# Summing eight products per head on VectorE: three contiguous additions in place of one strided tensor_reduce

## The edit

The first addition folds the eight terms to four, in place in `z` (4 blocks of 256 values, 1024 per partition), the second four to two (512 values), and the third writes the last sum to `aT` (256 values). Each link waits for the addition before it. The layout of `z` and all else stay.

```diff
             def sum_terms(n, s):
 
                 dve.wait_ge(conv_used, n + 1)
-                V.tensor_reduce(aT[:, :, s * HC:(s + 1) * HC], z[:, :, :].rearrange("p l (t c) -> p l c t", t=8),
-                                AX.X, ALU.add).then_inc(head_summed, 1)
+                H4, H2, H1 = 4 * HC, 2 * HC, HC
+                link(V.tensor_tensor(z[:, :, 0:H4], z[:, :, 0:H4], z[:, :, H4:2 * H4], ALU.add))
+                link(V.tensor_tensor(z[:, :, 0:H2], z[:, :, 0:H2], z[:, :, H2:2 * H2], ALU.add))
+                V.tensor_tensor(aT[:, :, s * HC:(s + 1) * HC], z[:, :, 0:H1], z[:, :, H1:2 * H1], ALU.add)\
+                    .then_inc(head_summed, 1)
...
-LINKS = 67
+LINKS = 83
```

## The computation

```python
def _L0_xattn_ref(k, v, q, ssm_kernel, D, head_dim):      # k = v = ctx, q = layernorm(x); 8 x 256 x 512
    kv = einsum('bhil,bhjl->bijhl', k_, v_)                # 32 heads of 8 channels: 8 x 8 products
    y = irfft(rfft(kv, n=2*L) * rfft(ssm_kernel, n=2*L))[..., :L]   # causal long convolution
    out = y + kv * D
    out = einsum('bijhl,bhil->bjhl', out, q_)              # <- the sum over i, eight products
    ...
x = x + _L0_xattn_ref(ctx_2048, ctx_2048, _layernorm(x), L0_xattn_ssm_kernel, L0_xattn_D, 8)
# feed-forward block: 4-bit weights unpacked and scaled, silu(gate) * up, down, RMS norm
x = x + _L0_ffn_ref(_layernorm(x), ...)
```

## Where the time went without the edit

| what | value |
|---|---|
| time, median of 3 | 641.25 us |
| profiled execution: its time / its span | 642.39 us / 640.6 us |
| TensorE matmul busy | 536.8 us (84%) |
| VectorE busy | 507.1 us (79%) |
| ScalarE busy | 239.0 us (37%) |
| GpSimd busy | 180.5 us (28%) |
| the tensor_reduce of `sum_terms` | 118.7 us, 32 of 3708 ns |
| its share of the chain that ended last | 4% |

### One profiled run, no edit

How to read it: one execution, slowest core, us unless ns; L and a number is a source line. 1 busy time by engine, 2 the same in 40 slices (tenths; PEclk the granted TensorE clock), 3 DMA queues, 4 the chain that set the end, 5 groups by cost and what they waited for, 6 DMA issues and landing times.

```text
span 640.6 us, 8647 instructions
## 1 busy us (share of the span) xinstructions
PE 536.8 (84%) x3130; PEld 307.2 (48%) x3130; DVE 507.1 (79%) x917; ACT 239.0 (37%) x399; POOL 180.5 (28%) x117
## 2 busy tenths in 40 slices
PE   0645535632989999998899999998999999999995
PEld 0434324432555665554456655544556655444442
DVE  6999999999988988595799996958999969322222
ACT  2523554564683432125532312345232215222200
POOL 1573456334158774000233310003323100000000
PEclk9767787775899999999999999999999999999998
DMA  8200103000301010005211000051111001100001
GB/s 184 60 17 16 31 20 83 1 1 1 99 1 34 18 33 17 1 1 164 68 34 29 22 16 1 0 180 49 33 33 33 0 0 34 34 0 2 0 17 49
DMA packets 19498, 22.67 MB, mean 35 GB/s; under 512 B 4554, under 2 KB 13258, under 8 KB 19466
## 3 DMA queue, kind: packets, MB, share of 16 engines
q1 hardware_dynamic: 17162, 18.06, 10.6%
q10 hardware_dynamic: 2304, 4.20, 2.3%
HBM read 17.97 MB, written 4.28 MB: 35 GB/s over the span
## 4 chain that ended last, share of the span: by engine, by line
PE 58%; DVE 23%; issue 8%; ACT 4%; POOL 3%; DMA 3%; SPq 1%; ACTq 0%; DVEq 0%; POOLq 0%
PE psF L1010 27%; PE psF L1022 16%; PE psA L967 13%; DVE aT L526 4%; DVE xlT L606 4%; DVE hT L605 4%; DMA ct<-in_ctx_dram 3%; DVE hT L609 2%; DVE z L512 2%; POOL hT L360 1%; DVE small L451 1%; PE psA L986 1%; SPq L257 1%; PE psA L976 1%; ACT cn L752 1%
## 5 line engine op out<-in xcount | busy, mean ns | idle before, releaser
L1010 PE MATMUL psF<-xlT,wgu 128*128 128x512 f16 x1056 | 234.0, 380 | 0.0
L967 PE MATMUL psA<-kv,toe 128*128 128x288 f16 x960 | 143.7, 315 | 48.0 <-DVE z L519 33.4
L1010 PEld LDWEIGHTS psF<-xlT,wgu 128*128 128x128 f16 x1056 | 103.5, 98 | 119.6 <-issue 0.8
L967 PEld LDWEIGHTS psA<-kv,toe 128*128 128x128 f16 x960 | 101.4, 107 | 88.6 <-issue 48.9
L325 POOL TENSOR_TENSOR prod<-kT 128x1024 f32<-128x1024 f32 x32 | 76.8, 2399 | 224.3 <-ACT kT L734 129.8
L526 DVE TENSOR_REDUCE aT<-z 128x256 f32<-128x2048 f32 x32 | 118.7, 3708 | 0.3
L1022 PE MATMUL psF<-wd,hT 128*128 128x512 f16 x528 | 115.6, 379 | 0.0
L1022 PEld LDWEIGHTS psF<-wd,hT 128*128 128x128 f16 x528 | 51.5, 98 | 60.9
L734 ACT ACTIVATE hT<-sg 128x512 f16<-128x512 f32 x44 | 27.8, 631 | 94.8 <-DVE sg L616 94.8
L616 DVE SCALAR_TENSOR_TENSOR sg<-psF,cst,sg 128x512 f32<-128x512 f32 x44 | 32.7, 742 | 35.0 <-PE psF L1010 30.2
L734 ACT ACTIVATE kv<-prod 128x1152 f16<-128x1152 f32 x32 | 37.1, 1161 | 52.2 <-POOL prod L328 52.2
(11 more groups left out here) (114 smaller groups left out, 471.5 us busy)
## 6 DMA issues: line engine op xcount, KB each, us to landing
toe<-toe_scratch SPq DMA_DIRECT2D x32, 256.0 KB, 3.1
ct<-in_ctx_dram SPq DMA_DIRECT2D x16, 256.0 KB, 4.4
xt<-in_x_dram SPq DMA_DIRECT2D x16, 256.0 KB, 5.0
out_dram<-xt ACTq DMA_DIRECT2D x16, 256.0 KB, 2.9
xlT<-_ffn_gate_up_packed_dram SPq DMA_DIRECT2D x1, 704.0 KB, 9.1
packed_d<-n_L_ffn_down_packed_dram SPq DMA_DIRECT2D x1, 352.0 KB, 7.2
toe_scratch<-aT SPq DMA_DIRECT2D x1, 80.0 KB, 5.6
aT<-_L_xattn_ssm_kernel_dram SPq DMA_DIRECT2D x1, 64.0 KB, 1.8
```

The source lines that it names most:

```text
L967: last = T.matmul(psA[:, l, 0:NP_], toe[:, par, a, (l - m) * P:(l - m + 1) * P], kv[:, par, b, m * NP_:(m + 1) * NP_], start=(m == 0 and i ...
L1010: last = T.matmul(psF[:, 2 * par + which, :], wgu[:, a, k, c0:c0 + P], xlT[:, b, k, :], start=(k == 0 and i == 0), stop=(k == LB - 1 and i ...
```

## Timing with the edit

The edit cost 1.0% of the run time.

The changed kernel takes 648.11 us (median of 4 runs, 647.22 to 648.46) against 641.08 us (640.74 to 641.61) measured beside it: the ratio is 1.0105, 95% interval 1.0092 to 1.0118. It is 7 us slower.

What follows compares the result with a forecast made beforehand. TensorE was taken to bound groups 2 and 3 narrowly; group 0 looked VectorE-bound, but held up in a loop without the sum. Terms: 10 + 3 - 2 = +11 us, giving 652 us, between 638 and 659 us.

Steps and rivals of the forecast that it cites:

- The sum of an undisturbed head: The three additions by themselves: about 2.3 us by the slope of other two-input instructions, against 3.74 us for the reduction.
- Groups 2 and 3: Heads bound narrowly by TensorE: sum 4.8 us, head 0.9 us over 8.85 us, so 5 us a group, 10 us together.
- 1.2 us of slack: In groups 2 and 3, about 1.2 us taken off the 6 us that seven steps add to a group.
- The wait for the product: In groups 2 and 3, the first addition waits some 2.1 us for GpSimd's product if the engines take turns.
- GpSimd's short product: In groups 2 and 3, GpSimd's next short product (0.45 us) goes between and adds 0.4 us to the sum.
- weights too: In group 1 GpSimd is busier, handling weights as well: 3 us added.
- Group 0: Unpacking, ScalarE's scaling and GpSimd's work form a loop without the sum, so a shorter sum saves only some 2 us.

## Afterwards

### Why the prediction was right, and which of its terms were off

**The main cause: the additions and GpSimd's instructions hold each other up, and GpSimd's product doesn't hold up the reduction.** The kernel became 7.0 us slower for it. Alone, the first addition takes 1.21 us; in groups 2 and 3, where GpSimd's product of the next head starts just before it, it takes 3.25 us. With the product cut from 1152 to 8 values per partition in these groups it took 1.22 us again, and the changed kernel fell from 648.1 us to 642.6 us, while the kernel before fell from 641.5 us to only 639.7 us. In the stretch from the first convolution to the first down matmul of these groups the changed kernel came back from 72.97 us a group to 70.7 us, the time with the reduction. The reduction took 3.7 us with or without the product. That three dependent additions are slower as such is ruled out: with the additions in group 0 alone, where no GpSimd instruction runs beside them, the kernel was 5.6 us faster. The Trainium skill says this in its page "SBUF — State Buffer", section "Who interferes with whom": a VectorE instruction with two SBUF inputs contends with a GpSimd instruction that reads SBUF, the ports that the two engines share are an exclusive lock, and on trn2 a tensor_reduce never contends. The traces agree: the first addition ended 1.08 us after the end of the product, having needed 1.21 us alone, so it did nearly all its work after it, and the reduction's longest instance of 32 was 3.76 us, its shortest 3.63 us.

**The sum of an undisturbed head was right.** The prediction took 2.3 us for the three additions from the slope of other two-input instructions. Without a GpSimd instruction beside it the sum took 2.3 us up to the start of VectorE's next instruction, 1.3 us less than the reduction (3.6 us by the same measure). The waits between the additions cost little: 1.21 us, 0.69 us and 0.42 us start 1.24 us and 0.73 us apart.

**Groups 2 and 3: right mechanism, over-sized.** The prediction had 4.8 us for the sum and 0.9 us more for a head, over seven steps and less 1.2 us of slack on TensorE's side: 5 us for a group. Measured were 4.5 us for the sum, 9.42 us for a head instead of 8.85 us, which is 0.57 us more, and 2.3 us for a group. The wait for the product was sized rightly (2.1 us forecast, 2.0 us measured). Two terms failed. GpSimd's short product, which was to go between the first two additions for 0.45 us, made the second last 0.83 us instead of 0.69 us, so it cost only 0.14 us. And only six heads of a group were longer: in the last two GpSimd has no product left to form, and the first addition takes 1.21 us. Six times 0.57 us is 3.4 us, so about 1.1 us was slack, as forecast. With the additions in these two groups alone the kernel took 646.0 us instead of 641.6 us, 4.5 us more where 10 us had been forecast.

**Group 1: under-sized.** The prediction added 3 us for "weights too" without working it out. With the additions in group 1 alone the kernel took 649.8 us instead of 641.5 us, 8.3 us more. In the group's first heads GpSimd runs several instructions in a row, and after each of them VectorE gets in just one. In three of these heads the sum waits for GpSimd in each of its three additions, and one of these sums lasts 6.2 us, where the reduction takes 3.7 us. In the last two heads of the group the first addition takes 1.44 and 1.22 us, and the other two are not held up. VectorE was not the only loser: the subtraction of the weights' low parts stretched from 1.40 us to 2.37 us (the same 128x640 form), and TensorE waited 0.5 to 1.4 us for it in three heads, where it had waited 0.3 us in one.

**Group 0: under-sized gain.** The prediction saw rightly that a middle head gains almost nothing: its period went from about 12.63 us to 12.41 us, since VectorE's unpacking is held up by GpSimd's instructions, which follow the unpacking through ScalarE and not the sum. There the next unpacking instruction waits in place of the sum: it took 1.30 us beside GpSimd's split of a product, where it had taken 0.27 us after it. The prediction gave all of group 0 only 2 us. With the additions in group 0 alone the kernel took 635.9 us instead of 641.5 us, 5.6 us less.

The prediction left out both ends of the group. The profiles of both kernels put the first convolution of group 1 5.9 us sooner. By the starts of one of the multiplications ahead of each sum (128x1024), the first two periods shortened by 1.3 us each (41.68, 55.76 and 69.63 us before, 41.04, 53.84 and 66.46 us after), and the five behind them by 0.8 us together. From the last head's multiplication on, 2.0 us are gained: the turn back, the normalisation and the last unpacking follow the last sum. The remaining 0.6 us stand before the first sum has run, so they don't come from the change. What share each of the last steps has was not tried alone.

**So the total was closer than its terms.** Forecast were -2, +3 and +10 us, +11 us in all; measured were -5.6, +8.3 and +4.5 us, which add up to the measured +7 us. Two terms were too small and of opposite sign, so that their errors of 3.6 and 5.3 us largely cancelled, and the third was 5.5 us too large. That the total came within 4 us is partly luck; the sign of each term and the hold-up in groups 2 and 3 are not.

### What to carry to other kernels

Before a strided reduction on VectorE is replaced by additions, look at what GpSimd does in the same microseconds: a reduction that runs undisturbed beside GpSimd may be worth more than shorter additions with two SBUF inputs. To have one SBUF input is not enough for that: the int32 tensor_scalar instructions of the unpacking have one, and those of 128x128 took 0.21 to 0.28 us undisturbed but up to 2.35 us, and one of 2.25 us ran beside GpSimd's product. Price the change by stretch, since the same edit gained 5.6 us where GpSimd was idle during the sum and lost 12.7 us where it was not; here it pays to make it in group 0 alone (635.9 us). When both engines' busy times rise with the same work, read the instructions' minimum and median before believing the busy share.

### What the runs showed of the hardware that was not expected

- A chain of two-input VectorE instructions can wait once for each of them. In group 1 only one of VectorE's got in after each GpSimd instruction, so a 0.42 us addition lasted 2.34 us beside a product that takes 2.2 us alone. Splitting work in three gave GpSimd two more chances to go first.
- The hold-up is for whole instructions, both ways. GpSimd's short product, 0.45 us before, shows 1.44 us in group 3, because it waits for the end of the first addition (478.09 + 1.44 = 479.53 us, the addition ends at 479.21 us).
- The reduction seems to pay for its stride. It reads 2048 values per partition, 64 apart, in 3.7 us; another reduction of the kernel, also of 2048 f32 values but contiguous ones (128x4 f32<-128x2048 f32), takes 2.29 us. The Trainium skill, page "VectorE: DVE Perf Modes", section "The perf-mode tier table (the rule you actually need)", has tensor_reduce at one rate only, 1x. These two rows show a difference of 1.4 us, though they differ in operation (maximum of absolute values, sum) and in the number of results as well, so that the stride is the likely cause and was not isolated.
